# A recurrent layer's last pass: square-sum of the middle state on VectorE, copy of its transpose on ScalarE

**Profile.** How to read it: one execution, slowest core, us unless ns; L and a number is a source line. 1 busy time by engine, 2 the same in 40 slices (tenths; PEclk the granted TensorE clock), 3 DMA queues, 4 the chain that set the end, 5 groups by cost and what they waited for, 6 DMA issues and landing times.

```text
span 125.0 us, 2658 instructions
## 1 busy us (share of the span) xinstructions
PE 114.3 (91%) x699; PEld 90.3 (72%) x699; DVE 88.4 (71%) x386; ACT 82.1 (66%) x308; POOL 67.6 (54%) x112
## 2 busy tenths in 40 slices
PE   6989999989998989899979999899999999998761
PEld 6988888879995867667857887666767676775640
DVE  4356777676567877777776657787887888788761
ACT  4145656687468888997869767667777766776410
POOL 6434988777027365400000229877777878777510
PEclk9999999999999999999999999999999999999998
DMA  3985000000000000000000000020202112020211
GB/s 101 276 277 207 3 0 8 0 0 0 5 0 0 0 0 3 0 5 0 0 0 3 0 5 3 3 84 0 84 0 84 39 56 84 0 84 0 84 47 45
DMA packets 3343, 4.96 MB, mean 40 GB/s; under 512 B 448, under 2 KB 1344, under 8 KB 3328
## 3 DMA queue, kind: packets, MB, share of 16 engines
q1 hardware_dynamic: 3024, 4.46, 10.7%
q0 software_dynamic: 160, 0.26, 0.7%
q10 hardware_dynamic: 144, 0.07, 0.2%
HBM read 2.69 MB, written 2.10 MB: 38 GB/s over the span
## 4 chain that ended last, share of the span: by engine, by line
PE 74%; DVE 10%; issue 6%; ACT 4%; POOL 3%; DVEq 1%; ACTq 0%
PE bank L1037 10%; PE bank L1017 10%; PE bank L1056 8%; PE bank L921 6%; PE bank L936 6%; PE bank L995 5%; PE bank L938 4%; PE bank L1025 4%; PE bank L1057 4%; PE bank L1004 3%; PE bank L914 2%; PE bank L1076 2%; PE bank L873 2%; DVE W L756 2%; PE bank L1008 2%
## 5 line engine op out<-in xcount | busy, mean ns | idle before, releaser
L327 POOL TENSOR_SCALAR XN<-X,MV,RSTD 128x128 f32<-128x128 f32 x32 | 25.0, 796 | 15.4 <-DVE RSTD L614 15.4
L336 POOL TENSOR_TENSOR FS<-FSQ 128x256 f32<-128x256 f32 x16 | 11.7, 728 | 22.3 <-DVE DIAG L708 19.8
L1017 PE MATMUL bank<-CS,XNT 128*128 128x256 f32 x64 | 16.5, 380 | 0.0
L1037 PE MATMUL bank<-WCT,PV 128*128 128x128 f32 x64 | 14.7, 311 | 1.1 <-DVE OUT L774 0.4
L474 ACT ACTIVATE SQE<-W 128x129 f32<-128x129 f32 x30 | 9.4, 313 | 7.6 <-DVE W L756 7.3
L1056 PE MATMUL bank<-PXT,WT 128*128 128x128 f32 x58 | 13.9, 321 | 0.5 <-DVE WT L699 0.5
L1056 PEld LDWEIGHTS bank<-PXT,WT 128*128 128x128 f32 x58 | 8.6, 188 | 6.8 <-DVE WT L699 5.3
L1037 PEld LDWEIGHTS bank<-WCT,PV 128*128 128x128 f32 x64 | 9.5, 188 | 5.3 <-issue 1.9
L756 DVE SCALAR_TENSOR_TENSOR W<-UZ,RT,bank 128x129 f32<-128x129 f32 x30 | 10.5, 350 | 3.7 <-ACT RT L515 2.8
L774 DVE SCALAR_TENSOR_TENSOR OUT<-bank,RINV,XF 128x128 f32<-128x128 f32 x32 | 11.1, 348 | 2.5 <-PE bank L1037 1.0
L367 POOL TENSOR_TENSOR PV<-VT,WT 128x128 f32<-128x128 f32 x16 | 7.3, 458 | 9.1 <-issue 8.8
(11 more groups left out here) (187 smaller groups left out, 289.6 us busy)
## 6 DMA issues: line engine op xcount, KB each, us to landing
X<-in_L_attn_x_dram SPq DMA_DIRECT2D x8, 256.0 KB, 5.9
out_dram<-OUT SPq DMA_DIRECT2D x7, 256.0 KB, 2.0
out_dram<-OUT SPq DMA_DIRECT2D x2, 128.0 KB, 2.1
WP<-in_L_attn_W_rh_dram ACTq DMA_DIRECT2D x1, 64.0 KB, 2.0
WP<-in_L_attn_W_lh_dram SPq DMA_DIRECT2D x1, 64.0 KB, 2.2
ANG<-in_L_ffn_theta_dram POOLq DMA_DIRECT2D x1, 64.0 KB, 3.7
WV<-in_L_attn_Wv_dram SPq DMA_DIRECT2D x1, 64.0 KB, 3.4
ANG<-in_L_ffn_phi_dram POOLq DMA_DIRECT2D x1, 64.0 KB, 3.5
```

Source lines behind the costliest of these rows:

```text
L327: pool.tensor_scalar(XN[:, t, :], X[:, t, :], MV[:, t, 0:1], RSTD[:, t:t + 1], ALU.subtract, ALU.mult).then_inc(S["xn_done"], 1)
L336: pool.tensor_tensor(FS[:, f % 2, :, :], FSQ[:, f % 2, :, 0:P], FSQ[:, f % 2, :, P:2 * P], ALU.add).then_inc(S["ffn_sum"], 1)
L1017: last = pe.matmul(FB[:, i * 2 * P:(i + 1) * 2 * P], XNT[:, tile(2 * f + i)], CS[:, :], start=True, stop=True)
L1037: pe.matmul(OUT_BANKS[j % 3], PV[:, j % 4, :], WCT[:, :], start=True, stop=True).then_inc(S["y_done"], 1)
```

**Old kernel.**

| what | value |
|---|---|
| time, median of three runs | 126.9 us |
| span of the profiled execution | 125.0 us |
| TensorE busy (matmul) | 114.3 us, 91% of the span |
| VectorE busy | 88.4 us, 71% |
| ScalarE busy | 82.1 us, 66% |
| GpSimd busy | 67.6 us, 54% |
| 94 to 108 us (last pass): TensorE / VectorE / ScalarE / GpSimd | 14.0 / 11.4 / 9.7 / 10.9 us |
| mean granted TensorE clock | 0.997 of full speed |

**Task.**

```python
def rms(z):
    return z / jnp.sqrt(jnp.mean(z * z, axis=-1, keepdims=True) + EPS)

O_lh = polar_orthogonal(W_lh)          # 12 iterations
O_rh = polar_orthogonal(W_rh)
q = jnp.einsum('btc,dc->btd', x, Wq)
v = jnp.einsum('btc,dc->btd', x, Wv)
def step(h, q_t):
    h_new = rms(h @ O_lh.T + q_t @ O_rh.T)
    return (h_new, h_new)
h0 = jnp.broadcast_to(identity, (B, C))
_, qs = jax.lax.scan(step, h0, jnp.swapaxes(q, 0, 1))
Y = jnp.einsum('btc,dc->btd', qs * v, Wc)
...
real = jnp.einsum('bti,io->bto', x, jnp.cos(theta + theta_noise))
imag = jnp.einsum('bti,io->bto', x, jnp.sin(phi + phi_noise))
ffn = jnp.sqrt(real * real + imag * imag)
...
xn = _layernorm(x, axis=-1)
x = x + attention(xn, ...) + ffn(xn, ...)
```

**Patch.** In the last pass ScalarE's square of WMID with its accumulated sum is left out, and VectorE forms the same sum with one multiply-and-add instruction that stands between the middle state and the second sum. The copy of WMID's transpose from PSUM to SBUF goes from VectorE, where it stood between the second sum and W, to ScalarE, where it stands behind the root. The first pass has had this VectorE square-sum in its turn 0 already.

```diff
+            def mid_transposed(m, j):
+                act.wait_ge(tm_done, j // 2 + 1)
+                if j >= 4:
+                    act.wait_ge(S["pv_done"], j - 3)
+                act.copy(WTM[m % 2][:, :], TM).then_inc(wtm_ready, 1)
+
...
                 else:
-                    act.wait_ge(mid_ready, m - GUESSES + 2)
-                    act.activation(SQM[:, 0:E], WMID[:, 0:E], ACT.Square, accum_out=SSM[:, 0:1]).then_inc(ssm_ready, 1)
                     act.wait_ge(ssm_ready, m - GUESSES + 2)
                     act.activation(RT[:, j:j + 1], SSM[:, 0:1], ACT.Sqrt, scale=1.0 / C).then_inc(rm_ready, 1)
+                    mid_transposed(m, j)
...
             def mid_norm(m):
-                dve.wait_ge(mid_ready, 1)
+                dve.wait_ge(mid_ready, m - GUESSES + 2 if m else 1)
                 dve.tensor_tensor_reduce(out=SQM[:, 0:E], in0=WMID[:, 0:E], in1=WMID[:, 0:E], scale=1.0,
                                          scalar=0.0, op0=ALU.mult, op1=ALU.add,
                                          accum_out=SSM[:, 0:1]).then_inc(ssm_ready, 1)
...
-            def mid_transposed(m, j):
-                dve.wait_ge(tm_done, j // 2 + 1)
-                if j >= 4:
-                    dve.wait_ge(S["pv_done"], j - 3)
-                dve.tensor_copy(WTM[m % 2][:, :], TM).then_inc(wtm_ready, 1)
...
             for m in range(GUESSES, LAST):
                 j = MOVES[m][0]
                 mid(m, j)
+                mid_norm(m)
                 second(m, j)
-                mid_transposed(m, j)
                 end(m, j)
```

**Effect.** Run time stayed within half a per cent, up by 0.5%.

The kernel became slower: 127.58 us after (median of 14 runs, 126.98 to 128.01) against 126.90 us before (14 runs, 126.58 to 127.37). The ratio is 1.005, with a 95% interval of 1.0033 to 1.0066.

A forecast was written before the change was run, and what follows sets the result against it. The prediction took a chain in the last pass, not an engine's total, as the bound. 0.08 us a step for 14 steps and 0.12 for two made 1.4 us less: 125.6 us, 8 times in 10 between 124.7 and 126.8.

The forecast's parts named there:

- The last pass is paced by a chain through the middle state: Last pass: middle state, ScalarE's square, readout and root, then W set the pace; 0.77 us in each of 16 steps.
- The square-sum costs 0.30 us on VectorE: Last pass: VectorE's square-sum would take 0.30 us, as the same instruction on the same tile took 295 ns.
- From the middle state to W it takes 0.65 us in place of 0.77: Last pass: with square and readout off ScalarE, the stretch from middle state to W would be 0.12 us shorter.
- the second sum just hides under the root: Last pass: the second sum, 0.35 us behind the square-sum, would be done at about 0.6 to 0.65 us.
- Of the 0.12 us gained, 0.03 to 0.05 is lost behind the feed-forward matmuls: TensorE, last pass: W's transpose waits behind four feed-forward matmuls running 1.03 us, losing 0.03 to 0.05 us in 14 steps.
- The copy of the middle state's transpose gives nothing on VectorE, and on ScalarE it has next to no room: Last pass: W waits for the root anyway; copied behind the root, GpSimd's product comes up to 0.05 us later.
- The strongest way to the other side was the late copy: Late copy delays GpSimd's product; its projection holds up next recurrence matmul 0.15 us beyond the gain: 128 us; slower chance 0.12.

**Why the prediction was wrong.**

It forecast 125.6 us, 1.3 less (its terms add up to 1.36); the kernel became 0.68 us slower. The main cause is that VectorE's square-sum of the middle state, whose two inputs both lie in SBUF, did not finish while a GpSimd addition of two SBUF tensors ran. It took 295 ns where it ran alone, but a median of 362 ns and up to 839 ns in the last pass, and its readout began 0.08 us behind the end of GpSimd's addition. With GpSimd's additions cut to one column the square-sum took 295 to 300 ns in every turn, and the changed kernel took 125.69 us where the kernel before with the same cut took 126.97. That it is the second SBUF input shows in two kernels that write the middle state twice and multiply the copies: beside the same addition the square-sum took 0.67 us with the second copy in SBUF and 0.29 us with it in PSUM, and the kernels took 136.36 and 131.02 us (one run each).

The Trainium skill has the rule, in "SBUF — State Buffer", section "Who interferes with whom": a VectorE instruction with two SBUF inputs contends with a GpSimd instruction that reads SBUF, because its second input comes through a read interface that the two engines share. These traces agree for GpSimd's additions.

The prediction went step by step:

- *The last pass is paced by a chain through the middle state (the even step's), the root of its square-sum and the end state W (the odd step's).* Right. A turn was 2.87 us before and followed the square-sum step by step: 2.84 us in the steady turns of the changed kernel, 2.77 us where nothing held the square-sum.
- *The square-sum costs 0.30 us on VectorE, by the one instance in the trace before.* This is the step that failed: the square-sum's overlap with GpSimd was put at nothing. That instance, at 35.6 us, ran while GpSimd was idle. In the last pass GpSimd spends about half of each turn on two additions of 0.73 us. In a steady turn the square-sum starts 0.22 us before the end of the first, and takes 0.36 to 0.37 us: of the expected gain 0.03 us a turn is left. In the first and third turn it starts just behind the start of an addition, and takes 0.84 and 0.80 us; in the second it takes 0.46. Above 0.295 us each, that is 1.2 us in the first three turns and 0.8 us in the twelve behind them.
- *From the middle state to W it takes 0.65 us in place of 0.77, and the second sum just hides under the root.* Close to right where the square-sum was free: 0.67 us with the additions cut short, the second sum (VectorE's instruction behind the square-sum, a term of W) ending at 100.21 us and the root at 100.18. With the additions in place it was 0.75 us in a steady turn.
- *Of the 0.12 us gained, 0.03 to 0.05 is lost behind the feed-forward matmuls.* Not seen: with the additions cut short the stretch from the middle state to W lost 0.10 us, and a steady turn the same 0.10 us.
- *The copy of the middle state's transpose gives nothing on VectorE, and on ScalarE it has next to no room.* Mostly right. With this copy alone moved the steady turn stayed at 2.87 us, and the time was 127.12 us against 126.94, a ratio of 1.0032 (1.0006 to 1.0058). The loss is small and its cause was not found.
- *The strongest way to the other side was the late copy: it delays GpSimd's product, whose projection would block the next recurrence matmul.* The time did end on that side, but in the main not in that way: in the steady turns that matmul still started 0.05 to 0.06 us behind its own operand, with the copy alone moved and in the changed kernel. Only in the second turn of the last pass did the projection hold it up: it started 0.27 us behind in both, against 0.22 in the kernel before. That is 0.05 us, and the late copy is not shown to be its reason.

The sum closes. Without the hold the change gave 1.28 us (125.69 against 126.97); by the lengths of the square-sum in one profiled execution the hold added an estimated 2.0 us; the difference, 0.7 us, is about the 0.68 that was measured.

In the kernel before, every VectorE instruction that met GpSimd's additions in the last pass had at most one tensor input in SBUF (the others came from PSUM), so the profile of before had no hold to show. What could be read there is that the moved instruction would be the first with two, and that GpSimd would be inside an addition when it starts. In the turn of the kernel before whose middle state ends at 103.16, the additions run from 102.68 to 103.41 and from 103.36 to 104.09:

```profile
102.68 0.73 POOL L341 TENSOR_TENSOR XF<-X,FR 128x256 f32<-128x256 f32 x1
...
103.36 0.73 POOL L336 TENSOR_TENSOR FS<-FSQ 128x256 f32<-128x256 f32 x1
```

**What to carry to other kernels.**

When an operation moves to VectorE, take its price from an instance that ran beside the same GpSimd work, and look at where its inputs lie: two tensors in SBUF beside a two-input GpSimd addition of 0.73 us cost up to 0.54 us here (0.84 in place of 0.30). A square-sum of a tile with itself has two such inputs, while the sums it stood between had one in PSUM. When a duration spreads from 0.30 to 0.84 us in one kernel, lay the other engines' ends beside its end: a constant distance (here 0.08 us) points at the wait, and cutting that engine's work short tests it.

**What the hardware showed that was not expected.**

A GpSimd instruction with one SBUF tensor and two per-row scalars did not hold VectorE. In the first pass, four instructions of this kind run from 43.08 to 46.21 us, with two VectorE instructions inside that have both tensor inputs in SBUF. Timeline of the kernel after:

```profile
43.08 3.13 POOL L327 TENSOR_SCALAR XN<-X,MV,RSTD 128x128 f32<-128x128 f32 x4 [2.87 <-DVE RSTD L619]
...
43.53 0.28 DVE L749 CUSTOM_DVE_ANT_0 SQU<-UZ 128x129 f32<-128x129 f32 x1
...
44.31 0.41 DVE L735 CUSTOM_DVE_ANT_0 SQM<-W,UZ,GROWN 128x128 f32<-128x128 f32 x1 [0.17 <-DVE GROWN L727]
```

They take 0.28 and 0.41 us, the same as outside such stretches (283 to 309 and 409 to 412 ns over all 13 of each). Three such stretches of the first pass hold seven of these instructions, none longer than these ranges. By the rule of the Trainium skill in "SBUF — State Buffer", section "Who interferes with whom", a GpSimd instruction that reads SBUF contends with such a VectorE instruction. These traces differ for the instruction with one SBUF tensor, and the measurement decides: here only the two-input additions were seen to hold VectorE. Why the two differ was not tested.

The wait also went the other way. In a steady turn of the changed kernel the square-sum starts 0.17 us before FS, the second of GpSimd's two additions in a turn; FS took a median of 778 ns there, against 729 in the kernel before. With the middle state written twice the square-sum started 0.2 us behind the start of FS, and FS took 726 ns, with the second copy in SBUF and in PSUM.
